# All stages spread over groups of 16 steps, one ring for u and gated y, silu in windows on ScalarE

**Trace summary.** How to read it: one execution, slowest core, us unless ns; L and a number is a source line. 1 busy time by engine, 2 the same in 40 slices (tenths; PEclk the granted TensorE clock), 3 DMA queues, 4 the chain that set the end, 5 groups by cost and what they waited for, 6 DMA issues and landing times. The chain is left out here.

```text
span 4324.4 us, 44925 instructions
## 1 busy us (share of the span) xinstructions
PE 3543.1 (82%) x13712; PEld 2040.1 (47%) x13712; DVE 3742.5 (87%) x4513; ACT 2175.7 (50%) x3454; POOL 3710.8 (86%) x1796
## 2 busy tenths in 40 slices
PE   6797878878888787878878788787887878878777
PEld 2444445444444445445445454444544444454444
DVE  6988979889898888979889798898988989888886
ACT  4555454554645446454454544546454464544542
POOL 2979889798888979889798897989989888897996
PEclk8887979889798897979979799797988979889797
DMA  4534445354454444535445353444535445354453
GB/s 159 174 131 169 163 135 182 130 167 158 142 180 132 171 151 149 183 118 180 147 151 180 127 182 131 167 163 135 189 125 170 153 144 185 125 176 146 145 172 106
DMA packets 362786, 669.49 MB, mean 155 GB/s; under 512 B 40721, under 2 KB 41105, under 8 KB 361266
## 3 DMA queue, kind: packets, MB, share of 16 engines
q1 hardware_dynamic: 362546, 666.63, 45.8%
HBM read 648.64 MB, written 17.83 MB: 154 GB/s over the span
## 5 line engine op out<-in xcount | busy, mean ns | idle before, releaser
L543 POOL TENSOR_TENSOR dbu<-u,b_rep 128x1024 f32<-128x1024 f32 x1024 | 2406.8, 2359 | 493.8 <-DVE hp L605 362.5
L420 ACT ACTIVATE src<-delta,a_sb 128x512 f32<-128x512 f32 x2048 | 1373.8, 685 | 1132.1 <-DVE chd L614 986.2
L605 DVE TENSOR_TENSOR_SCAN src<-src,dbu 128x512 f32<-128x512 f32 x1280 | 1517.0, 1213 | 130.6 <-POOL dbu L543 85.4
L260 PE MATMUL yt<-ident,chd 128*128 128x128 f32 x5120 | 891.2, 318 | 320.4 <-DVE chd L614 319.7
L260 PEld LDWEIGHTS yt<-ident,chd 128*128 128x128 f32 x5120 | 709.3, 164 | 857.4 <-DVE chd L614 580.3
L605 DVE TENSOR_TENSOR_SCAN hp<-src,dbu 128x512 f32<-128x512 f32 x768 | 908.9, 1207 | 127.0 <-ACT src L420 120.7
L550 POOL TENSOR_TENSOR hp<-hp,c_rep 128x1024 f32<-128x1024 f32 x384 | 904.9, 2357 | 0.0
L614 DVE TENSOR_TENSOR chd<-src,c_rep 128x512 f32<-128x512 f32 x1280 | 826.6, 674 | 0.0
L260 PE MATMUL yt<-ident,hp 128*128 128x128 f32 x3072 | 549.3, 331 | 265.9 <-POOL hp L550 265.7
L260 PEld LDWEIGHTS yt<-ident,hp 128*128 128x128 f32 x3072 | 458.9, 173 | 493.8 <-POOL hp L550 352.7
L336 PE MATMUL pb<-xnt,w_zt 128*128 128x512 f32 x1024 | 539.1, 628 | 76.0 <-DVE sz L657 75.4
(11 more groups left out here) (91 smaller groups left out, 2554.3 us busy)
## 6 DMA issues: line engine op xcount, KB each, us to landing
b_rep<-bc_dram SPq DMA_DIRECT2D x1024, 256.0 KB, 3.8
c_rep<-bc_dram SPq DMA_DIRECT2D x1024, 256.0 KB, 3.7
w_xt<-in_w_in SPq DMA_DIRECT2D x128, 256.0 KB, 4.4
w_zt<-in_w_in SPq DMA_DIRECT2D x128, 256.0 KB, 4.5
side<-in_x SPq DMA_DIRECT2D x96, 256.0 KB, 4.2
out<-side SPq DMA_DIRECT2D x64, 256.0 KB, 4.4
x_in<-in_x SPq DMA_DIRECT2D x32, 256.0 KB, 3.9
wc_sb<-in_w_out SPq DMA_DIRECT2D x2, 1024.0 KB, 8.6
```

Of the source, the lines that this page charges most:

```text
L260: mm = e.matmul(yt[i][:, j, :], data[:, m % 3, i, j * P:(j + 1) * P], ident[:, :], is_transpose=True, start=False, stop=k % NS == NS - 1 a ...
L420: e.activation(src[q % 3][:, :], delta[:, ring(b, tile), :], ACT.Exp, bias=0.0, scale=a).then_inc(n_decay, 1)
L543: e.tensor_tensor(dbu[:, k % 3, :, :], u[:, s:s + PAIR, :], b_rep[k % 3][:, None, :].broadcast_to([P, PAIR, TOK]), ALU.mult).then_inc(n_db ...
L605: e.tensor_tensor_scan(to, src[q % 3][:, :], dbu[:, k % 3, i, :], 0.0, ALU.mult, ALU.add).then_inc(n_scan, 1)
```

**Timings so far.**

| | before |
|---|---|
| median of 3 runs | 4326.01 us |
| the profiled execution | 4326.24 us, span 4324.4 us |
| VectorE busy | 3742.5 us (87%) |
| GpSimd busy | 3710.8 us (86%) |
| TensorE matmuls busy | 3543.1 us (82%) |
| ScalarE busy | 2175.7 us (50%) |
| granted TensorE clock, mean | 0.857 |

**Computes.**

```python
xn = layernorm(x)                                  # (16, 512, 512)
x_, z = split(einsum('bld,ed->bel', xn, W_in), 2)  # 1024 channels each
u = silu(causal_conv4(x_) + conv_b)
dt_r, Bm, Cm = split(u @ W_x.T)                    # 32 + 16 + 16
delta = softplus(dt_r @ W_dt.T + dt_bias)
# per channel and state n of 16, over 512 tokens:
state = state * exp(delta * A[n]) + (delta * u) * Bm[n]
y = sum_n state * Cm[n]
y = (y + D * u) * silu(z)
s = (y @ H) @ W_out.T                              # H a scaled Hadamard matrix of 1024
g = silu(einsum('btd,rde->bte', xn, factors) / sqrt(8) + bias)
out = x + s * g
```

**Modification.** The stages of a batch are placed anew at fixed places of each group of 16 steps, over about seven groups; GpSimd multiplies by C in five steps of 16 instead of six. ScalarE computes silu with its own function, from the table set that holds it, in two windows a group (a third in the first group), each between two table loads; VectorE's 20 silu products a batch are gone. u and gated y share a ring of 26 tiles, delta one of four. The x projection's tiles are summed in the two halves of a bank, and VectorE adds the halves. The norm's transposes go to bank pb instead of pf. The Hadamard fold of the output weights moves from VectorE to GpSimd. The waits are rewritten to fit.

```diff
-RING = 12
+UG = 26
+SZ = 6
+GF = 6
...
-POOL_C = (1, 4, 6, 9, 11, 13)
...
-NORM = [-63.5 + 1.25 * j for j in range(TT)]
-X_TILE = [-59 + 5 * i for i in range(DT)]
-X_PROJ = -19
-DT_TILE = [-13.5 + 1.25 * i for i in range(DT)]
-LN_TABLE, TANH_TABLE = -12.5, -1.5
-Z_TILE = [22 + 2.5 * i for i in range(DT)]
-FFN = [40 + 2.5 * j for j in range(TT)]
-OUT = [PERIOD + 4.75 + 4.25 * j for j in range(TT)]
-Y_BACK = [[23, 25.5], [33.5, 35], [50.5, 52], [65.5, 67]]
-BEGIN, END = -72, 26
...
-EIGHTHS = 8
+POOL_C = (1, 4, 7, 10, 13)
...
+PARTS = 16
+WINDOWS = (5.25, 14.25)
+FIRST_WINDOW = 2.25
+def norm_at(b, j):
+    return (-96 if b == 0 else -72 if b == 1 else -89.4) + .65 * j
+def x_at(b, i):
+    if b == 0:
+        return -88 + 8 * i
+    if b == 1:
+        return (1.25, 7.75, 10, 17.25, 23.75, 26, 33.25, 39.5)[i] - PERIOD
+    return (-6 + (i + 1) // 2) * NS + (1.25 if i % 2 else 9.25 if i == 0 else 8)
+def taps_at(b, i):
+    if b == 0:
+        return x_at(b, i) + 2.5
+    if b == 1 and i in (1, 4, 7):
+        return x_at(b, i) + 2.25
+    return (x_at(b, i) // NS) * NS + (5.625 if x_at(b, i) % NS < 4 else 14.5)
+def x_silu_at(b, i):
+    if b == 0:
+        return x_at(b, i) + 3.75
+    first = (taps_at(b, i) // NS) * NS
+    return first + WINDOWS[1] if taps_at(b, i) - first < 14 else first + NS + WINDOWS[0]
+def z_at(b, i):
+    if b == 0 and i < 4:
+        return (-5, -3, 2.75, 3)[i]
+    return (i // PAIR - 1) * NS + 2.875 if i % 2 else (i // PAIR - 2) * NS + 9.625
+def z_silu_at(b, i):
+    if b == 0 and i < 4:
+        return FIRST_WINDOW if i < 2 else WINDOWS[0]
+    return (i // PAIR - 1) * NS + WINDOWS[0] if i % 2 else (i // PAIR - 2) * NS + WINDOWS[1]
+def ffn_at(b, j):
+    if b == 0:
+        return (11.25, NS + 3.75, NS + 11.25, 2 * NS + 3.75)[j]
+    return (j - 2) * NS + 11.25
+def ffn_silu_at(b, j):
+    first = (ffn_at(b, j) // NS) * NS
+    return first + (WINDOWS[0] if ffn_at(b, j) - first < 5 else WINDOWS[1])
+XP = -17
+def dt_at(i):
+    return (i // PAIR - 1) * NS + (6.5, 7.25)[i % PAIR]
+def out_at(j):
+    return PERIOD + j * NS + 4.25
+def y_back_at(i):
+    return (i // PAIR + 1) * NS + (1.75, 2.6)[i % PAIR]
+BEGIN, END = -112, PERIOD
 
...
@@ TensorE @@
+                        h = i % 2 * NX
+                        mm = e.matmul(pb[h:h + NX, :], wx_sb[:, i, :], ug[:, ring(b, i), :],
+                                      start=i < 2, stop=i >= DT - 2)
...
-                if part < 2 and 0 <= step - 1 < STEPS and not pooled(step - 1):
-                    accumulate(step - 1, part)
-                if part in (3, 4) and 0 <= step - 2 < STEPS and pooled(step - 2):
-                    accumulate(step - 2, part - 3)
-                if now == slot(X_TILE[0] - 1.5):
+                step, part = divmod(now, PARTS)
+                if part in (8, 10) and 0 <= step - 1 < STEPS and not pooled(step - 1):
+                    accumulate(step - 1, part // 2 - 4)
...
@@ ScalarE @@
+            def silu(b, now, part):
+                for i in range(DT):
+                    if part == 1 and now - part == slot(x_silu_at(b, i)) or b == 0 and part == 0 and now == slot(x_silu_at(b, i)):
+                        s = ring(b, i)
+                        e.wait_ge(n_tap.sem, n_tap.upto(b, (TAPS - 1) * (i + 1)))
+                        e.activation(ug[:, s, :], ug[:, s, :], ACT.Silu).then_inc(n_u.sem, 1)
+                for i in range(DT):
+                    if part == 2 and now - part == slot(z_silu_at(b, i)):
+                        e.wait_ge(n_z.sem, n_z.upto(b, i + 1))
+                        if b * DT + i >= SZ:
+                            e.wait_ge(n_g.sem, n_g.upto(b, i + 1 - SZ))
+                        if b == 0 and i == 0:
+                            e.wait_ge(p_fadd, FACTORS - 1)
+                        e.activation(sz[:, (b * DT + i) % SZ, :], z_bank(b, i)[:, :], ACT.Silu).then_inc(n_sz.sem, 1)
+                for j in range(TT):
+                    if part == 3 and now - part == slot(ffn_silu_at(b, j)):
+                        e.wait_ge(n_ffn.sem, n_ffn.upto(b, j + 1))
+                        if b * TT + j >= GF:
+                            e.wait_ge(n_sum.sem, n_sum.upto(b, j + 1 - GF))
+                        e.activation(gf[:, (b * TT + j) % GF, :], px[:, :], ACT.Silu).then_inc(n_gf.sem, 1)
 
...
-                        e.activation(x_bank(b, i)[:, :], u[:, ring(b, i), :], ACT.Tanh).then_inc(n_tanh.sem, 1)
...
+                for w in (*WINDOWS, FIRST_WINDOW):
+                    if 0 <= now <= slot(STEPS - 1) and now % (PARTS * NS) == slot(w) and (w > FIRST_WINDOW or step < NS):
+                        e.preload_act_table_set(SILU_SET)
+                        for k in range(1, 4):
+                            window(now, k)
+                        e.preload_act_table_set(LN_SET)
...
@@ GpSimd @@
+                if now == slot(x_at(0, 0) + 3):
+                    fold()
...
@@ VectorE @@
-                    if now == slot(X_TILE[i] + 4.125):
-                        e.wait_ge(n_tanh.sem, n_tanh.upto(b, i + 1))
-                        e.scalar_tensor_tensor(out=u[:, s, :], in0=x_bank(b, i)[:, :], scalar=1.0, in1=u[:, s, :],
-                                               op0=ALU.add, op1=ALU.mult).then_inc(n_u.sem, 1)
...
+                if now == slot(XP + 2.4):
+                    e.wait_ge(n_half.sem, n_half.upto(b, 1))
+                    if b > 0:
+                        e.wait_ge(n_dt.sem, n_dt.upto(b, 0))
+                        e.wait_ge(n_bc.sem, n_bc.upto(b, 0))
+                    e.tensor_tensor(xdbl[:, :], pb[0:NX, :], sp[1][0:NX, :], ALU.add).then_inc(n_xdbl.sem, 1)
...
-                    if now == slot(Z_TILE[i] + 2.125):
-                        e.wait_ge(n_ztanh.sem, n_ztanh.upto(b, i + 1))
-                        e.scalar_tensor_tensor(out=sz[:, i % 4, :], in0=sp[i % 2][:, :], scalar=1.0, in1=pb[:, :],
-                                               op0=ALU.add, op1=ALU.mult).then_inc(n_sz.sem, 1)
...
-                    if now == slot(FFN[j] + 2.375):
-                        e.wait_ge(n_ftanh.sem, n_ftanh.upto(b, j + 1))
-                        e.scalar_tensor_tensor(out=gf[:, j, :], in0=gf[:, j, :], scalar=1.0, in1=px[:, :],
-                                               op0=ALU.add, op1=ALU.mult).then_inc(n_gf.sem, 1)
```

More of the change, by code:

```diff
@@ L67, in dves, with ffns @@
     return k - pools(k)
+def ffns(q):
+    return (1, 3)[q] if q < 2 else q + 3
 class Count:
@@ L135, in program @@
         power = sb("power", [P, 1])
-        had = yts[:, 0, 0, :]
+        had = hp[:, 0, 0, 0:P]
+        x_in = [side[1][:, :], side[0][:, :], yts[:, 0, :, :].rearrange("p a b -> p (a b)"),
+                yts[:, 1, :, :].rearrange("p a b -> p (a b)")]
         src = [ps(f"src{i}", [P, TOK]) for i in range(3)]
@@ L211, in program, with ring, z_bank, out_bank @@
         p_fold = sem("p_fold")
[L213 to L218, removed]
+        f_part = [f_sb[:, :, :], gf[:, 0:4, :], sz[:, 0:4, :]] + [ug[:, i:i + 4, :] for i in (8, 12, 16, 20)]
+        f_part.append(chd[:, 0:2, :, :].rearrange("p a b c -> p (a b) c"))
+        fold_b = [b_rep[0], b_rep[1], c_rep[0], c_rep[1], c_rep[2], c_rep[3], sp[0], sp[1]]
+        def ring(b, i):
+            return (b * DT + i) % UG
         def final(b):
             return b == BATCH - 1
-        def ring(b, i):
-            return (b * DT + i) % RING
         def x_bank(b, i):
             return (pf, pb, px)[i % 3] if b == 0 else pf
[L230 to L234, removed]
+        def z_bank(b, i):
+            return px if b == 0 and i in (1, 3) else pb
+        def out_bank(b, j):
+            return pb if final(b) and j % 2 else px
         def due(now, norm, front, back):
             for b in range(BATCH):
-                at = now - b * PERIOD * EIGHTHS
-                if BEGIN * EIGHTHS <= at < (PERIOD + END) * EIGHTHS:
+                at = now - b * PERIOD * PARTS
+                if BEGIN * PARTS <= at < (PERIOD + END) * PARTS:
                     norm(b, at)
@@ L358, in back @@
                     for k in range(KT + 1):
-                        if now == slot(FFN[j] + .375 * k):
+                        if now == slot(ffn_at(b, j) + .4 * k):
                             if k == 0:
[L361 to L364, removed]
+                                q = b * GROUPS + int(ffn_at(b, j) // NS)
+                                if b == 0 and j == 0:
+                                    e.wait_ge(p_fscale, 1)
+                                    e.wait_ge(n_sz.sem, n_sz.upto(0, 4))
                                 else:
+                                    e.wait_ge(n_g.sem, 2 * q)
                                     e.wait_ge(n_gf.sem, n_gf.upto(b, j))
+                                    if q >= GROUPS:
+                                        e.wait_ge(n_o.sem, q - GROUPS + 1)
                             if k < KT:
@@ L390, in _ @@
             for now in TIMES:
-                step, part = divmod(now, EIGHTHS)
```

(117 more changed lines are left out.)

273 lines of the change are left out of this document (129 added, 144 removed).

**Effect.** The kernel now needs 5.6% less time.

The changed kernel takes 4087.0 us (median of 4 runs, 4080.32 to 4090.27) against 4326.33 us before: a ratio of 0.9444, 95% interval 0.9427 to 0.946, or 239 us less. That is inside the range of the prediction and 147 us above its likeliest case.

What follows compares the result with a forecast made beforehand. VectorE and GpSimd, each busy 231 of 264 us a batch, were taken to bound the kernel together. VectorE's 224 plus 16 idle gives 240 us a batch; 16 x 240 + 100 = 3940 us, range 3820 to 4130.

Steps and rivals of the forecast that it cites:

- likeliest case: Whole kernel: 16 batches of 240 us plus 100 us outside them, 3940 us.
- the even spread: Stages placed evenly over each group: expected to recover half of the 33 us a batch lost to bunched stages.
- the saving of work: VectorE per batch: 13.4 us of products off, 5.4 us of C products and 0.7 us addition on; net 7 less, 224.
- the silu windows are hidden: ScalarE, eight windows a batch: some 4.3 us without decays each, nearly hidden by three ready decays, about 5 us of VectorE work.
- lead-in and tail: Time outside the 16 batches: 4324 less 16 times 264, to stay near 100 us.
- the idle time recovered: VectorE per batch: half of 33 us idle recovered, 224 + 16 = 240 us; 232 with little left idle, 252 with almost nothing recovered.
- the C product as part of a saving: GpSimd loses four C products a batch, 9.4 us, to 221; VectorE gains eight, 5.4 us.
- ScalarE's windows would set the pace: Silus wait for late taps or matmuls, scans lose 4.3 us at eight windows a batch: 291 us, 4756 us; slower: chance 0.08.

**Why the prediction was right, and where it was too low.**

**Main cause.** The kernel gains 239 us: VectorE, busy 87% of the time before, loses 114 us of work and 122 us of idle time. The idle time that went is that in which VectorE's silu products waited for ScalarE's tanh (11.0 us a batch before, none after), its norm for GpSimd (3.6, none) and its scans for decays (10.6, now 5.7); against it stand 6.1 us more for GpSimd's dbu and 5.3 us for the turned y. By single parts, from runs of the kernel with one thing changed at a time:

| kernel | us | VectorE busy | its idle time | GpSimd busy |
|---|---|---|---|---|
| before | 4326.3 | 3742.5 | 581.9 | 3710.8 |
| new placement and silu windows, old amounts of work | 4103.5 | 3741.1 | 360.0 | 3733.0 |
| and without the products that stood for VectorE's silu products | 4005.1 | 3553.0 | 446.3 | 3730.6 |
| and one C product of 16 moved to VectorE: the change | 4087.0 | 3628.7 | 459.8 | 3592.1 |
| the change, GpSimd's side work spaced | 3948.9 | 3617.7 | 323.2 | 3590.6 |

(Idle is the profiled span less the busy time.) The new placement with its windows is worth 223 us, the silu products' work 98, and the moved C products cost 82: 223 + 98 - 82 = 239. In the old placement, leaving out the silu products and moving the C products gave 219 us by themselves, 121.5 of it VectorE's work, so the parts overlap: 223 + 219 would be 442. One overlap is seen: the wait for the tanh, 11.0 us a batch, is in neither of the two kernels. The stall at a group's end belongs to the new placement: in the old one with the work taken off VectorE waited 19 us in all for dbu, in the changed kernel 189.

So the 223 us are not the even spread alone. No run has the windows without the new placement, or the placement without the windows and the larger rings of u, z and FFN tiles, and how much of the 223 us each gave is not shown.

**Right: the saving of work.** The prediction had 7 us a batch off VectorE, from eight silu products for u, eight for the gate, four for the FFN less eight C products and one sum. Measured: 113.8 us over 16 batches, 7.1 each. What that work was worth in time was not forecast apart from the rest.

**Right: the silu windows are hidden.** It expected three ready decays to cover some 4.3 us of two table loads and silus. A window in the middle of the run took 4.2 us, and VectorE ran on through it: two scans, two C products and three convolution taps. Of the run's 129 windows only two, at its start, had a wait of VectorE for a decay close behind them, 3.1 us together. VectorE's wait for decays is 5.7 us a batch in all, and about 4.2 of that is one other stall (below). The Trainium skill, "ScalarE: Activation LUTs", section "What ACT_TABLE_LOAD costs", gives a load 1283 ns, which this trace has exactly (1283 ns), and with its drain 2.66 us a switch; here a load began at 2021.43 us and the silu behind it at 2022.72, so no drain showed.

**Right: lead-in and tail.** About 100 us was predicted to lie outside the 16 batches; it was 102 us.

**Wrong in size: the idle time recovered.** The step was that the even spread would give back half of the 33 idle us a batch and leave 16, for 240 us a batch. The change gave back 7.6 (122 us over 16) and a batch takes 249.2 us. The half had no working behind it; that the sum came near is in part luck, as more than half of the 19.5 us a batch of waits that went were those for the tanh, which end where VectorE's silu products go, spread or not. The missing 9.2 us times 16 are the 147 us between 3940 and 4087. Most of that went to a stall of 3.3 to 3.5 us at the end of three of four groups: GpSimd's side work of a group, two delta sums, two products delta * u and the output sum, 1.28 us each, stood in a run with two C products of 2.36 us, GpSimd made three dbu in 14 us, and three buffers of dbu did not carry VectorE over. With only four of those five moved on the table, and the store behind them, the kernel took 3948.9 us, 138 less, with VectorE's work nearly unchanged and its wait for dbu 4.9 us a batch instead of 11.6. The changed kernel's table had all that was needed to see it: delta sums at 8.4 and 9.15, the output sum at 8.5, the products at 10.7 and 11.4, C products at 8.5 and 11.5 of 16. I had read "spread evenly" and not added up GpSimd's column.

**Wrong in kind: the C product as part of a saving.** The prediction counted 9.4 us a batch off GpSimd as a gain beside 5.4 us added to VectorE, since "VectorE and GpSimd bound the kernel together": both were busy 231 of 264 us. Equal busy time was not equal weight. With the silu products gone, GpSimd stands waiting for scans 23 us a batch, while VectorE is nearly full (in one stretch of 15.6 us VectorE was busy all of it and GpSimd 12.79). With the C products put back on GpSimd alone the kernel took 4005.1 us, 82 less: VectorE's work is 76 us less, and GpSimd's 138 us more filled its own waits for scans (6 us a batch instead of 23). They cost VectorE 1.6 us a batch more of waiting for dbu (13.2 against 11.6), less than the 2.7 us by which its wait for the turned y fell.

**Rivals.** That ScalarE's windows would set the pace fell by the trace, as told above. That only the work, or only the new placement with its windows, made the gain fell by the two runs that have one without the other (4107.9 and 4103.5 us). TensorE's clock is not likely to have made the gain: the mean granted clock is 0.857 before and 0.867 after, and in the changed kernel's slowest stretch, 1891.2 to 1906.9 us, at 0.50 (1.2 GHz) VectorE was busy 15.15 of 15.7 us.

**Left open.** Once a batch the changed kernel has a stall of 4.2 us of another kind. ScalarE, then VectorE:

```profile
2014.64 0.78 ACT L557 ACTIVATE ug<-pf,ch,cw 128x512 f32<-128x512 f32 x1 [7.29 <-PE pf L366]
```

```profile
2016.04 1.23 DVE L732 TENSOR_TENSOR_SCAN src<-src,dbu 128x512 f32<-128x512 f32 x1 [4.24 <-ACT src L509]
```

ScalarE's first convolution tap stands in its order before the next decays and waits for an x tile that TensorE has not ended. TensorE had stood 3.3 us for the norm's copies and then ran at a granted clock of 0.50 until about 2009 us, where two matmuls of 512 columns took 1.92 us against 1.02 at 2010 us. No run here moved the tap. Nor was it tried whether the C product back on GpSimd and the spaced side work add up.

**What to carry to other kernels.**

When two engines are equally busy over a period, find which of them waits where: add up each one's queued work between two points of the table, in the order of issue, and compare with how many buffers lie between the engines. A side stage is cheap only where that engine is ahead, so space it over the whole group, and give movable work to the engine that idles in that part, whatever the totals say: here the kernel with GpSimd busy 3731 us and VectorE 3553 was faster than the one with 3592 and 3629. An engine that waits in program order for another's answer, as VectorE did for the tanh, loses time at each such trip, so count the trips that a change ends. Two cures of the same idle time do not add, so measure each alone.

**What the runs showed of the hardware.**

A VectorE product of 128x512 float32 took 674 ns when one input lay in PSUM, and a mean of 1576 ns (median 1720, from 657 up to 2893) with both in SBUF, in this run the same tile, while GpSimd was busy 92% of the span; GpSimd's own dbu grew from 2364 to 2423 ns. In the kernel before and in the changed one nearly every large product of VectorE in the steady part reads a PSUM bank. The Trainium skill, "SBUF — State Buffer", section "Who interferes with whom", says that a VectorE instruction with two SBUF inputs contends with a GpSimd instruction that reads SBUF; this case agrees, with the numbers above. The fastest of them, 657 ns, shows that two inputs in SBUF are not slow by themselves; no run had such products beside an idle GpSimd. An experiment that adds dummy work must copy the operands' memories too, or it prices something else: that error here was 288 us of engine time, and it nearly gave the wrong verdict on the spread.
